# Output bias of an attention layer computed as two rows and turned back, with the interaction weights requested by another engine

**Trace summary.** The page is one execution under the profiler, slowest core; times in us unless marked ns, Lnnn a source line. Parts: engine busy times, 40 slices in busy tenths (PEclk is TensorE's granted clock), DMA queues, the critical chain, the costliest instruction groups (busy, mean ns, idle before and its releaser), DMA issues. The chain is left out here.

```text
span 3244.4 us, 42334 instructions
## 1 busy us (share of the span) xinstructions
PE 3052.1 (94%) x16400; PEld 2562.9 (79%) x16400; DVE 1471.5 (45%) x2390; ACT 994.0 (31%) x1606; POOL 210.0 (6%) x275
## 2 busy tenths in 40 slices
PE   9999999998999999999799999998799999588886
PEld 7888888886888888888799999998688888256565
DVE  3222222222521144122566677666434342788871
ACT  3111111112621145112333433333313231444432
POOL 4000000000101121111000000000000000000000
PEclk9999999999999999999899999999799999789997
DMA  5222222232634355235422222222443422311100
GB/s 173 79 78 78 77 75 77 78 103 66 194 101 101 100 162 156 74 88 144 156 104 103 92 83 84 103 103 97 141 145 128 156 90 91 122 51 58 58 6 7
DMA packets 138970, 323.12 MB, mean 100 GB/s; under 512 B 22784, under 2 KB 55568, under 8 KB 132752
## 3 DMA queue, kind: packets, MB, share of 16 engines
q1 hardware_dynamic: 114032, 240.23, 22.1%
q0 software_dynamic: 24864, 81.89, 8.6%
HBM read 219.31 MB, written 102.76 MB: 99 GB/s over the span
## 5 line engine op out<-in xcount | busy, mean ns | idle before, releaser
L41 PE MATMUL psum<-w_hi,x_hi 128*128 128x512 f32 x1152 | 449.3, 390 | 7.7 <-DVE w_lo L205 7.7
L43 PE MATMUL psum<-w_hi,x_lo 128*128 128x512 f32 x1152 | 449.1, 390 | 0.0
L42 PE MATMUL psum<-w_lo,x_hi 128*128 128x512 f32 x1152 | 449.1, 390 | 0.0
L41 PE MATMUL psum<-h_hi,w_hi 128*128 128x512 f32 x1024 | 399.8, 390 | 3.6 <-DVE s_lo L502 3.2
L43 PE MATMUL psum<-h_hi,w_lo 128*128 128x512 f32 x1024 | 398.6, 389 | 0.0
L42 PE MATMUL psum<-h_lo,w_hi 128*128 128x512 f32 x1024 | 398.4, 389 | 0.0
L205 DVE TENSOR_TENSOR w_lo<-w_raw,w_hi 128x512 fp32r<-128x512 f32 x144 | 99.0, 692 | 560.2 <-ACT w_hi L171 560.0
L475 DVE TENSOR_TENSOR w_lo<-w_raw,w_hi 128x512 fp32r<-128x512 f32 x176 | 121.5, 691 | 440.7 <-ACT w_hi L417 439.9
L171 ACT ACTIVATE w_hi<-w_raw 128x512 fp32r<-128x512 f32 x144 | 90.8, 631 | 603.8 <-PE psum L43 603.7
L41 PEld LDWEIGHTS psum<-w_hi,x_hi 128*128 128x128 f32 x1152 | 217.0, 188 | 52.8 <-DVE x_lo L220 7.7
L417 ACT ACTIVATE w_hi<-w_raw 128x512 fp32r<-128x512 f32 x176 | 110.8, 630 | 465.0 <-PE psum L43 456.1
(11 more groups left out here) (239 smaller groups left out, 6058.5 us busy)
## 6 DMA issues: line engine op xcount, KB each, us to landing
w_raw<-in_w SPq DMA_DIRECT2D x320, 256.0 KB, 2.7
y_scratch<-y_rows POOLq DMA_DIRECT2D x64, 256.0 KB, 2.3
z<-y_scratch POOLq DMA_DIRECT2D x16, 1024.0 KB, 6.3
oT_scratch<-o_hi SPq DMA_DIRECT2D x16, 1024.0 KB, 4.0
oT_scratch<-o_lo SPq DMA_DIRECT2D x16, 1024.0 KB, 5.9
oT_hi<-oT_scratch SPq DMA_DIRECT2D x16, 1024.0 KB, 10.3
oT_lo<-oT_scratch SPq DMA_DIRECT2D x16, 1024.0 KB, 11.7
ri_in<-RI_scratch SPq DMA_DIRECT2D x8, 2048.0 KB, 8.1
```

The costliest lines, as they stand in the source:

```text
L41: pe.matmul(out, a_hi, b_hi, start=start, stop=False)
L42: pe.matmul(out, a_hi, b_lo, start=False, stop=False)
L43: return pe.matmul(out, a_lo, b_hi, start=False, stop=stop)
```

**Starting point.**

| | us |
|---|---|
| median of 3 runs | 3245.49 (3242.41 to 3246.16) |
| the profiled execution | 3246.0 |
| its span in the trace | 3244.4 |
| TensorE busy in the span | 3052.1 (94%) |
| VectorE busy | 1471.5 (45%) |
| ScalarE busy | 994.0 (31%) |
| GpSimd busy | 210.0 (6%) |

**Task.**

```python
out_r = jnp.einsum('bhnm,bhmd->bhnd', w, vr).transpose(0, 2, 1, 3).reshape(Bsz, N, D)
out_i = jnp.einsum('bhnm,bhmd->bhnd', w, vi).transpose(0, 2, 1, 3).reshape(Bsz, N, D)
attn_r = out_r @ Wo_r.T + bo_r
attn_i = out_i @ Wo_i.T + bo_i
R = jnp.einsum('bnd,ned->bne', attn_r, int_Wr) - jnp.einsum('bnd,ned->bne', attn_i, int_Wi)
I = jnp.einsum('bnd,ned->bne', attn_r, int_Wi) + jnp.einsum('bnd,ned->bne', attn_i, int_Wr)
```

**Modification.** Wo bv is computed the other way round: bv is the stationary operand (two columns), Wo the moving one, so that a bank holds two rows of 512 for each part. VectorE copies the rows to memory, and TensorE turns them back in eight pieces. The weight mix of token 0 stands behind the bias add on VectorE. bv has a slot of its own, so that all five pieces are requested in the attention's last block. The interaction weights are requested by GpSimd, ahead of its stores, and no longer by SyncE between the loads of oT. The small constants of all stages share one semaphore, so the counts waited for change.

```diff
-            for j in range(4):
+            for j in range(5):
                 t["d_split"].load(sp, j)
             store_o(NBLK - 1)
...
+        bias_row = rr[0:2, :, :]
...
-            split.load(sp, 4)
             sp.wait_ge(t["o_stored"], 32 * (NBLK // 2 + 1))
             load_o(0, 0, True)
-            load_w(0)
             sp.wait_ge(t["o_stored"], 32 * (NBLK + 1))
             load_o(0, 1, False)
             with sp.Fori(1, N) as n:
-                load_w(n)
                 load_o(n, 0, False)
                 load_o(n, 1, False)
...
         def _(pool):
+            def load_w(n):
+                if not (isinstance(n, int) and n == 0):
+                    pool.wait_ge(w_lo, 12 * n)
+                for m, slot in ((0, REAL), (1, SUM)):
+                    pool.dma_start(w_raw[:, slot, :, :].rearrange("p k f -> p (k f)"),
+                                   t["wint"][n][:, m].rearrange("p k f -> p (k f)")).then_inc(w_loaded, 16)
...
+            load_w(0)
             with pool.Fori(0, N - 1) as n:
+                load_w(n + 1)
                 store(n, 0)
                 store(n, 1)
...
             for e in range(2):
                 pe.wait_ge(split.lo_done, 2 * e + 3)
+                for kt in range(DT):
+                    mm = mm3(pe, bank[0:2, e, :], bv[0][:, e, kt, :], bv[1][:, e, kt, :],
+                             wo[0][:, e, kt, :], wo[1][:, e, kt, :], kt == 0, kt == DT - 1)
+                mm.then_inc(bias_done, 1)
+            for e in range(2):
+                pe.wait_ge(bias_ready, e + 1)
                 for dt in range(DT):
-                    for kt in range(DT):
-                        cols = slice(dt * P, (dt + 1) * P)
-                        mm = mm3(pe, bank[:, 3, (e * DT + dt) * 2:(e * DT + dt) * 2 + 2],
-                                 wo[0][:, e, kt, cols], wo[1][:, e, kt, cols],
-                                 bv[0][:, e, kt, :], bv[1][:, e, kt, :], kt == 0, kt == DT - 1)
+                    mm = pe.transpose(bank[:, 3, (e * DT + dt) * 2:(e * DT + dt) * 2 + 2],
+                                      bias_row[:, e, dt * P:(dt + 1) * P], t["ident"][0:2, 0:2])
             mm.then_inc(bias_done, 1)
-            pe.wait_ge(bias_ready, 1)
+            pe.wait_ge(bias_ready, 3)
...
-            dve.wait_ge(consts_loaded, 16)
-            mix_weights(0)
-            dve.wait_ge(bias_done, 1)
+            dve.wait_ge(consts_loaded, 64)
+            for e in range(2):
+                dve.wait_ge(bias_done, e + 1)
+                dve.tensor_copy(bias_row[:, e, :], bank[0:2, e, :]).then_inc(bias_ready, 1)
+            dve.wait_ge(bias_done, 3)
             dve.tensor_tensor(bo[:, :, :].rearrange("p e d -> p (e d)"), bo[:, :, :].rearrange("p e d -> p (e d)"),
                               bank[:, 3, 0:16:2], ALU.add).then_inc(bias_ready, 1)
-            dve.wait_ge(bias_ready, 1)
+            dve.wait_ge(bias_ready, 3)
+            mix_weights(0)
             unit(0, 0, True)
...
-        with nc.sbuf_tensor("ri", [P, 4, 2, 512], F32) as ri:
+        with nc.sbuf_tensor("ri", [P, 4, 2, 512], F32) as ri, nc.sbuf_tensor("bv_raw", [P, 16], F32) as bv_raw:
             t["ri"] = ri
             t["d_split"] = WeightSplit(
-                chip, "d_wo", [ri[:, i, :, :].rearrange("p c f -> p (c f)") for i in range(4)],
+                chip, "d_wo", [bv_raw[:, :]] + [ri[:, i, :, :].rearrange("p c f -> p (c f)") for i in range(4)],
```

More of the change, by code:

```diff
@@ L322, in encoder_second_layer @@
         s_stored = t["s_stored"]
-        consts_loaded = chip.sem("b_consts_loaded")
+        consts_loaded = t["consts_loaded"]
         b2_ready = chip.sem("b_b2_ready")
@@ L724, in dest @@
             return (q_r[x][:, dt], k3[x][:, dt, 1], q_i[x][:, dt], k3[x][:, dt, 0])[m]
-        consts_loaded = chip.sem("c_consts_loaded")
+        consts_loaded = t["consts_loaded"]
         mask_done = chip.sem("c_mask_done")
@@ L911, in _ @@
                 split.hi(act, j)
-            act.wait_ge(consts_loaded, 16)
+            act.wait_ge(consts_loaded, 48)
             projections_hi(0)
@@ L1014, in _ @@
             dve.wait_ge(mask_done, 1)
-            dve.wait_ge(consts_loaded, 16)
+            dve.wait_ge(consts_loaded, 48)
             projections_lo(0)
@@ L1054, in interaction_products @@
         bo = sb("bo", [P, 2, DT])
-        consts_loaded = chip.sem("d_consts_loaded")
+        bias_row = rr[0:2, :, :]
+        consts_loaded = t["consts_loaded"]
         bias_done = chip.sem("d_bias_done")
@@ L1080, in _ @@
             sp.dma_start(bo[:, :, :], t["bo"]).then_inc(consts_loaded, 16)
[L1082 to L1087, removed]
             def load_o(n, half, is_first):
@@ L1232, in _ @@
                 split.hi(act, j)
-            act.wait_ge(bias_ready, 1)
+            act.wait_ge(bias_ready, 3)
             unit(0, 0)
@@ L1373, in interference_and_top @@
         top_w3 = sb("top_w3", [P, 2])
-        consts_loaded = chip.sem("e_consts_loaded")
+        consts_loaded = t["consts_loaded"]
         ri_loaded = [chip.sem(f"e_ri_loaded{i}") for i in range(2)]
@@ L1559, in top3 @@
             def top3(q):
-                pe.wait_ge(consts_loaded, 64)
+                pe.wait_ge(consts_loaded, 128)
                 pe.wait_ge(h2_ready, q + 1)
@@ L1662, in gelu @@
             def gelu(q):
-                act.wait_ge(consts_loaded, 64)
+                act.wait_ge(consts_loaded, 128)
                 act.wait_ge(z_turned, 2 * (q + 1))
@@ L1847, in post @@
             def post(q):
-                dve.wait_ge(consts_loaded, 64)
+                dve.wait_ge(consts_loaded, 128)
                 dve.wait_ge(norm_step, 2 * (q + 1))
@@ L1955, in build @@
         t["sT"] = chip.scratch("sT_scratch", (2, 2, NBLK, P, DT, N, BLK))
+        t["consts_loaded"] = chip.sem("consts_loaded")
         t["y_stored"] = chip.sem("a_y_stored")
```

**After the run.** Change in run time: -0.39%.

The kernel after takes 3232.13 us (median of 7 runs, 3230.39 to 3235.57) against 3245.63 us before (7 runs): a ratio of 0.9961, 95% interval 0.9949 to 0.9973. The profiled execution spans 3230.6 us, 13.8 us less than the 3244.4 of before.

A forecast was written before the change was run, and what follows sets the result against it. The prediction took TensorE to be held by a chain of small work before the attention products. Starting about 14.5 us earlier, less 1.5 us of waits, gave 3245.5 - 13 = 3232.5 us, range 3227 to 3238.

The forecast's parts named there:

- Wide products shorten the way to the bias: Wo bv on TensorE: 24 wide products take 10.7 us at half clock, plus 3 us; bias ready near 2303.5.
- oT comes close to being the limit: Loads before the first attention product: oT issued at 2289.45, 13.2 us to land, arrives near 2302.7, close to the limit.
- the start near 2304: First attention product on TensorE: starts about 14.5 us earlier than before, near 2304.
- The 4 us that a full clock in the wide products was said to bring: Wo bv on TensorE: if wide products bring the clock up at once, the time is nearer 3228 us.
- A further 1.5 us given back to waits: TensorE behind the earlier start: 1.5 us lost again waiting for the second oT piece or for VectorE.
- The other side, weights crowding out oT: GpSimd's queue: weights delay oT, both land after 2313, TensorE waits at half clock, about 3248 us; slower given 0.02.

**Why the prediction was right, and which terms of it were off.**

**The outcome and its main cause.** The kernel went from 3245.63 to 3232.13 us (ratio 0.9961, 0.9949 to 0.9973), where 3232.5 us were forecast. The main cause lies in the head, the stretch between the first Wo bv product and the first attention product (Wo times oT, the loaded attention outputs): the bias add, which every product behind it waits for, is no longer held by the interaction weights. Before, the add stood on VectorE behind a mix of those weights, and they landed only at 2313 us of the span. With the mix moved behind the add and nothing else, the kernel took 3238.27 us against 3246.43 (ratio 0.9979), and the first attention product started 7.3 us sooner in the head. With nothing but the weights requested by GpSimd, so that they land earlier, it took 3239.16 against 3245.97 us (0.9978): either step removes the wait, and the kernel after with only the narrow products put back, which has both steps and the early fifth piece of Wo, gains no more than either by itself (3237.68 against 3245.97 us, 0.9979). The wide Wo bv products bring the rest of the gain, from 3237.68 to 3232.13 us, and only because the add no longer waits: with them alone the kernel took 3245.36 against 3245.97 us (ratio 0.9998), with TensorE waiting 15.7 us for VectorE.

**Wide products shorten the way to the bias: right in kind, too small in size.** The prediction reckoned 24 products at the half clock, 10.7 us, and 3 us for copies, turns and add: a bias 13.6 us behind the first product. It was there after 8.3 us. The products took 7.0 us (2290.4 to 2297.4), since the clock rose from 0.50 to 1.00 some 3 us into them, and only 1.4 us followed, since the first row was copied while the second was still being computed. The rise came later elsewhere (5.9 us into the same products with the weights given back to SyncE), so its size here is partly chance; it decided nothing, because oT came later still.

The saving lies in which side is stationary: with Wo there, 96 products of two columns, each with its own load of 128 columns, came at one per 0.21 us; with bv there, 24 products of 512 columns needed 24 loads of two columns. At the half clock a load of 128 columns took 333 ns and one of two columns 123 ns. The Trainium skill, page "TensorE: Matmul & The Clock Gate", section "LDWEIGHTS (loading the stationary operand)", says that a weight load's time goes with its columns and not with the contraction dimension. The trace agrees in kind on the columns; the other half isn't shown here, as the turns' loads of 128 columns from two partitions took 137 ns against 188 ns from 128 partitions, both at the full clock but with operands of another type.

**oT comes close to being the limit: it was the limit.** The prediction took oT's 13.2 us from the trace of before, to land at 2302.7, and put no price on the weights that now share the transfers. The first oT_lo took 16.1 us beside them, and TensorE stood idle for 6.4 us, up to 2304.91. It also lost the clock there: the first 5 us of attention products ran at 0.50. So two terms were off, the way to the bias too long and the landing too short. That they met was luck: the start near 2304 was forecast with the bias as the last to come, and it came at 2304.9 with oT as the last. The 4 us that a full clock in the wide products was said to bring, for about 3228 us, did not come for the same reason.

**A further 1.5 us given back to waits: not there.** The prediction took 1.5 us off for waits behind the start. TensorE waited neither for the second oT piece nor for VectorE up to the last interaction product, and the first interaction product stood 24.9 us behind the first attention product, as before. Relative to the head's start 14.1 us were won; the time shows 13.5.

**The other side, weights crowding out oT: seen in small.** The prediction feared that the weights on GpSimd's queue would hold oT past 2313 and bring 3248 us. They did delay it, but by less: the first oT_lo landed 14.4 us into the head, and 9.5 us into it with the weights on SyncE's queue behind it. With the weights given back to SyncE's queue and the rest of the change kept, the kernel took 3232.08 us (four runs), not told apart from 3232.13: oT then let TensorE begin 10.1 us into the head and not 14.5, but VectorE got its weights 10 us later, and both reached the first interaction product at 39.3 and 39.4 us. With the mix behind the add the queue shows no gain in the time; where the mix stands ahead of it, the queue alone gave 3239.16 us, ratio 0.9978. A second queue showed no higher rate: 399 GB/s with both at work in the kernel after (2295 to 2300 us), 419 GB/s with SyncE's alone in the kernel before (2305 to 2310 us). The Trainium skill, page "DMA: Bandwidth & Descriptors", section "Issuing engines are not separate DMA queues", says that transfers started by any engine run on the same 16 DMA engines; the two rates agree with it.

**The early fifth piece.** Wo and bv come in five pieces, and the prediction left out of its sum that the fifth is now requested earlier. With wide products and moved mix, but that piece requested only in this stage, the kernel took 3236.72 us; with it early, and the weights on SyncE's queue in both, 3232.08. The intervals of the two ratios overlap (0.9957 to 0.9982, 0.994 to 0.9974), so the difference is not certain, and its size rests on one trace each: 4.3 us at the last interaction product (462.7 and 458.4 us behind the head's start). Without it the traces show hardly more than the moved mix alone gives (463.0 us): the later weights let TensorE wait 4.6 us and fall to the half clock, so the wide products' part of the gain needs this piece. Whether weights that land earlier would do as well was not run.

**What stays open.** The queue's 1.6 us at the last interaction product in the traces (458.43 and 456.86 us) is not seen in the times. The kernel after with only the mix put back ahead of the add was not run, nor the early piece alone. For the first an estimate can be made: the weights had landed at 2300.15, so the two mixes would have ended at about 2304.8, and with the wide products alone TensorE began 2.5 us after the mixes' end, which gives a start near 2307.3 and not 2304.9. By that estimate the moved mix is worth only some 2.4 us once the weights come early.

**What to carry to other kernels.**

Where several short steps stand in a row before a long stage, write down for each engine when it could be ready, and shorten or reorder the one that is last; the others are worth nothing until it moves (a ratio of 0.9998 for the wide products alone; put back narrow in the kernel after, 3237.68 us and not 3232.13). On an engine that works in order, put what the long stage waits for ahead of what is only needed 20 us later, above all if the latter waits for a transfer. A transfer moved to another queue here delayed the loads beside it (oT_lo landed after 16.1 us and not 11.2): ask which of the two is needed first.

**What the runs showed of the hardware.**

TensorE ran the 96 products of two columns back to back for 20 us, busy in all of 10.00 us by the trace, and its granted clock stayed at 0.50 (1.2 GHz). With the 512-column products on two stationary columns it went to 1.00 (2.4 GHz) 2.9 us after their start in the kernel after, and 5.9 us after it with the weights given back to SyncE's queue. With the wide products alone the first 12 ran at 0.50; behind a wait of 2.1 us for the last piece of Wo five ran at full clock, and the last seven at 0.50 again. So the wide products do not hold the full clock in every run.

In the kernel after the clock fell during the wait of 6.4 us for oT: it was 0.99 from 2299 to 2300 us and 0.50 from 2300 us on. With the weights on SyncE's queue TensorE went from the turns to the attention products within 0.55 us, and the first 12 of them ran at full clock; behind a wait of 1.8 us for the second oT piece five more did, and then some 3 us of products ran at half.

The issue of the fourth oT load kept SyncE's queue for 7.25 us with the weights on GpSimd's queue, against 4.74 us before. With nothing but the queue changed it was the third load's issue that took long, 7.02 us against 3.91.
